# Routing stage of a ConvNet and mixture-of-experts layer: two or four slots for rows on their way to a scatter

## Chip, cores and metric

One core of one Trainium2 chip runs the whole layer in one launch. The metric is the device time of one execution in microseconds (us), the median over runs.

## What is computed

The input is 8 images of 256 channels by 64 x 64 positions, float32. A deformable convolution block with a residual comes first; then every position is a token (65,536 of them, 256 features each) of a top-1 mixture of 8 experts. Routing in the reference, cut to what matters:

```python
x = _ln_t(t).reshape(T, D)                        # normalised token rows
logits = x @ gate_w + gate_b
idx = jnp.argmax(probs, axis=-1)                  # the expert of a token
pos = (jnp.cumsum(one_hot, axis=0) * one_hot).sum(-1) - 1
kept = pos < C                                    # C rows fit an expert
buf = zeros((E, C, D)).at[idx, pos_safe].set(x, mode='drop')
```

The experts then work on `buf`, and each token fetches its row of their result.

## The kernel before, in words

The layer is a sequence of stages, each a function with its own block of engine programs: `conv_features`, `deform`, `resample`, `route`, `experts`, `combine`. A stage begins when all engines have left the one before. The change lies in `route` (from line 1001) alone.

`route` walks over 8 images (n) of 8 chunks (c) of 512 tokens: 64 chunks. For each chunk:

- SyncE (SP, L1105, L1106) loads x1 into one of two slots of `XC`. Load c waits until the gate matmuls of chunk c-2 are done; for c = 0 and c = 1 its count, `n * NCH + max(c - 1, 0)`, asks for all gates of the image before.
- TensorE (PE): `turn` (L1118) transposes the chunk into `psT` (L1123, 8 matmuls), then multiplies by the gate weights into `psG` (L1129, 16 matmuls, called the gate below); `count` (L1133) adds up the one-hot rows (L1136, L1138). `chunks` (L1082) sets the order: turn and gate of the next chunk, then count of this one. `turn` waits for the normalised rows of chunk c-2 (L1120); for c = 0 its count asks for those of the chunk directly before.
- VectorE (DVE): `statistics` of the next chunk (L1201, L1206) runs between the steps of `places` of this chunk (L1232 to L1261); `scales` of the next chunk (L1211, L1213) runs near the end of `places`. L1232 (`LT`) opens a chunk's `places`, L1240 makes the one-hot rows, L1248 (`PO`) needs the count, L1261 writes the destination rows into `IDX`.
- ScalarE (ACT): the square root (L1151), then four activations from `psT` into a slot of `XT`, the normalised rows (L1155).
- GpSimd (POOL): four indirect DMAs scatter `XT` rows to `xe` by `IDX` (L1174). Each adds 16 to the landing semaphore of its slot when its data has landed.

`XT` and `IDX` have two slots. So ACT before it writes `XT` (L1153) and DVE before it writes `IDX` (L1260) wait until the scatters of chunk c-2 have landed:

```python
act.wait_ge(sc_st[c % 2], n * (16 * NT * NCH // 2) + 16 * NT * (c // 2))
```

With NT = 4 a chunk adds 64 to its slot's semaphore. After the last chunk DVE works out tables and token weights (L1288 to L1320), POOL waits for all scatters, and `experts` begins.

Of the kernel before, what the change touches and what calls it, by code (L numbers as in the profile page):

```python
# [13 lines left out]
ALU = mybir.AluOpType  # L14
ACT = mybir.ActivationFunctionType
# [5 lines left out]
U32 = mybir.dt.uint32  # L21

P = 128
# [807 lines left out]
def resample(nc, x, op_w, op_b, ident_d, pix, geo, v_pad, om_raw, sampled, x1, flag):  # L831
# [13 lines left out]
    with ExitStack() as ctx:  # L845
# [17 lines left out]
        ROW = sb("ROW", [P, PT])  # L863
        IDX = sb("IDX", [P, 4, PT], U32)
        WC = sb("WC", [P, 4, PT])
# [43 lines left out]
        def _(pool):  # L909
            fast = pool.value_load(flag, min_val=0, max_val=1)  # L910
            with pool.If(fast < 1):
                with pool.Fori(0, B * TI) as t:
                    with pool.Fori(0, G) as g:
# [3 lines left out]
                        for j in range(NK):  # L917
                            pool.indirect_dma_start(
                                out=GV[:, j], out_offset=None, in_=values,
                                in_offset=bass.IndirectOffsetOnAxis(ap=IDX[:, j // PT, j % PT:j % PT + 1], axis=0)) \  # L920
                                .then_inc(got, 16)
# [5 lines left out]
        def _(dve):  # L927
# [3 lines left out]
            with dve.If(fast < 1):  # L931
                with dve.Fori(0, B * TI) as t:
                    with dve.Fori(0, G) as g:
# [22 lines left out]
                        for j in range(4):  # L956
                            V.tensor_scalar(IDX[:, j], ROW[:], float((j // 2 * WP + j % 2) * G), None, ALU.add)
                            ins = V.tensor_tensor(WC[:, j], FR[:, j // 2, 1], FR[:, j % 2, 0], ALU.mult)
# [42 lines left out]
def route(nc, x1, gate_w, gate_b, cst, xe, CAP, NJ, tables, yrow, wgt, passed):  # L1001


    B, C, HW = x1.shape
# [3 lines left out]
    NT = N // P  # L1008
    NCH = HW // N
    NK = B * NCH  # L1010
    NTOK = NK * NT
    KMAX = CAP // TM
    with ExitStack() as ctx:
        def sb(name, shape, dt=F32):
            return ctx.enter_context(nc.sbuf_tensor(name, shape, dt))
# [4 lines left out]
        def sem(name):  # L1020
            return ctx.enter_context(nc.semaphore(name))
# [11 lines left out]
        own = sb("own", [P, NTOK])  # L1033
        steps = sb("steps", [P, KMAX])
        jota = sb("jota", [P, NJ])
# [4 lines left out]
        STD = sb("p3_STD", [P, NT])  # L1040
        RS = sb("RS", [P, 2, NT])
        NB = sb("NB", [P, 2, NT])
        XT = sb("XT", [P, 2, NT, C])
        LT = sb("LT", [P, NT, E])
        MX = sb("MX", [P, NT])
        EQ = sb("EQ", [P, NT, E])
# [4 lines left out]
        POS = sb("POS", [P, NT])  # L1051
        ROW = sb("ROW", [P, NT])
        KEEP = sb("KEEP", [P, NT])
        IDX = sb("IDX", [P, 2, NT], U32)
        cnt = sb("cnt", [P, E])
        LALL = sb("LALL", [P, NTOK, E])
        OHALL = sb("OHALL", [P, NTOK, E])
# [1 line left out]
        small = sb("small", [P, 8, E])  # L1059
        CMP = sb("CMP", [P, E, KMAX])  # L1060
        JC = sb("JC", [P, NJ, E])
        JT = sb("JT", [P, 4, NJ])
        W1 = sb("W1", [P, NTOK])
        psT = ps("psT", [P, 2, 2, 2, C])
# [5 lines left out]
        t_mm, g_mm, c_mm = sem("t_mm"), sem("g_mm"), sem("c_mm")  # L1070
        st_done, mv_done, std_done, rs_done, nb_done = (sem(n) for n in ("st_done", "mv_done", "p3_std", "rs_done", "nb_done"))
        xt_done, idx_done, pos_step, oh_done = sem("xt_done"), sem("idx_done"), sem("pos_step"), sem("oh_done")
        sc_st = [sem(f"sc_st{i}") for i in range(2)]
        gw_mm, gw_done = sem("gw_mm"), sem("gw_done")
        fin, fin_act = sem("fin"), sem("fin_act")
        block = ctx.enter_context(nc.Block())
# [1 line left out]
        rows = [(gb, gate_b), (rank, cst["rank"]), (ebase, cst["ebase"]), (steps, cst["steps"]), (jota, cst["jota"])]  # L1078
        NC_IN = 16 * (len(consts) + len(rows) + 1)
        DCH = 13  # L1080

        def chunks(eng, front, back):  # L1082

# [61 lines left out]
        @block.scalar  # L1145
        def _(act):
            act.wait_ge(zeroed, 5)
            with act.Fori(0, B) as n:
                for c in range(NCH):
                    act.wait_ge(mv_done, n * (NT * NCH) + NT * (c + 1))  # L1150
                    nc.scalar.activation(STD[:], MV[:, :, 1], ACT.Sqrt, bias=eps[:]).then_inc(std_done, 1)  # L1151
                    act.wait_ge(nb_done, n * NCH + c + 1)
                    act.wait_ge(sc_st[c % 2], n * (16 * NT * NCH // 2) + 16 * NT * (c // 2))  # L1153
                    for t in range(NT):
                        nc.scalar.activation(XT[:, c % 2, t], psT[:, c % 2, t // 2, t % 2], ACT.Identity,  # L1155
                                             bias=NB[:, c % 2, t:t + 1], scale=RS[:, c % 2, t:t + 1]) \
                            .then_inc(xt_done, 1)
            act.wait_ge(fin, 2)
            nc.scalar.activation(LALL[:], LALL[:], ACT.Exp).then_inc(fin_act, 1)

        @block.gpsimd
        def _(pool):
            nc.gpsimd.memset(ones[:], 1.0).then_inc(zeroed, 1)
            nc.gpsimd.memset(ones_b[:], 1.0).then_inc(zeroed, 1)
            nc.gpsimd.memset(eps[:], 1e-5).then_inc(zeroed, 1)
            nc.gpsimd.memset(OH[:], 0.0).then_inc(zeroed, 1)
            nc.gpsimd.memset(cnt[:], 0.0).then_inc(zeroed, 1)
            with pool.Fori(0, B) as n:
                for c in range(NCH):
                    pool.wait_ge(xt_done, n * (NT * NCH) + NT * (c + 1))  # L1170
                    pool.wait_ge(idx_done, n * NCH + c + 1)
                    pool.sem_inc(passed, 1)
                    for t in range(NT):
                        pool.indirect_dma_start(  # L1174
                            out=xe, out_offset=bass.IndirectOffsetOnAxis(ap=IDX[:, c % 2, t:t + 1], axis=0),
                            in_=XT[:, c % 2, t], in_offset=None).then_inc(sc_st[c % 2], 16)
            for s in range(2):
                pool.wait_ge(sc_st[s], 16 * NT * NK // 2)

        @block.vector  # L1180
        def _(dve):
# [9 lines left out]
            V = nc.vector  # L1191
# [24 lines left out]
            def places(n, c, between, beside):  # L1216


                base = n * (DCH * NCH) + DCH * c
                done = [0]  # L1220

                def step(ins):
                    done[0] += 1
                    ins.then_inc(pos_step, 1)
                    if done[0] < 6:
                        next(between, None)
                    dve.wait_ge(pos_step, base + done[0])

                dve.wait_ge(rs_done, n * NCH + c + 1)
                dve.wait_ge(g_mm, n * NCH + c + 1)  # L1230
                tiles = bass.ds(n * (NT * NCH) + NT * c, NT)
                step(V.tensor_tensor(LT[:], psG[:, c % 2, :, :E], per(RS[:, c % 2], NT), ALU.mult))  # L1232
                step(V.tensor_tensor(LT[:], LT[:], over(gb[:], NT), ALU.add))
                V.tensor_copy(LALL[:, tiles], LT[:])
                step(V.tensor_reduce(MX[:], LT[:], AX.X, ALU.max))

                step(V.tensor_tensor(EQ[:], LT[:], per(MX[:], NT), ALU.is_equal))
                step(V.tensor_tensor(EQ[:], EQ[:], over(rank[:], NT), ALU.mult))
                step(V.tensor_reduce(FI[:], EQ[:], AX.X, ALU.max))
                V.tensor_tensor(OH[:, :NT], EQ[:], per(FI[:], NT), ALU.is_equal).then_inc(oh_done, 1)  # L1240
                for _ in between:
                    pass
                dve.wait_ge(oh_done, n * NCH + c + 1)
                V.tensor_copy(OHALL[:, tiles], OH[:, :NT])
                step(V.tensor_tensor(PB[:], OH[:, :NT], over(ebase[:], NT), ALU.mult))
                V.tensor_reduce(ROW[:], PB[:], AX.X, ALU.add)
                dve.wait_ge(c_mm, n * NCH + c + 1)
                step(V.tensor_tensor(PO[:], psC[:, :NT], over(cnt[:], NT), ALU.add))  # L1248
                step(V.tensor_tensor(PO[:], PO[:], OH[:, :NT], ALU.mult))
                V.tensor_tensor(cnt[:], cnt[:], psC[:, NT], ALU.add)  # L1250
                step(V.tensor_reduce(POS[:], PO[:], AX.X, ALU.add))
                beside()
                V.tensor_copy(PALL[:, tiles], POS[:])

                V.tensor_scalar(KEEP[:], POS[:], float(CAP), None, ALU.is_lt)
                step(V.tensor_tensor(ROW[:], ROW[:], own[:, tiles], ALU.subtract))
                step(V.tensor_tensor(ROW[:], ROW[:], POS[:], ALU.add))
                step(V.tensor_tensor(ROW[:], ROW[:], KEEP[:], ALU.mult))
                assert done[0] == DCH
                dve.wait_ge(sc_st[c % 2], n * (16 * NT * NCH // 2) + 16 * NT * (c // 2))  # L1260
                V.tensor_tensor(IDX[:, c % 2], ROW[:], own[:, tiles], ALU.add).then_inc(idx_done, 1)  # L1261

            def image(n, last):
                for c in range(NCH):
# [18 lines left out]
            def last(ins):  # L1283
# [8 lines left out]
            last(V.tensor_scalar(kept, cnt[:], float(CAP), None, ALU.min))  # L1292
            last(V.tensor_tensor(CMP[:], kept.unsqueeze(2).broadcast_to([P, E, KMAX]),
                                 steps[:].unsqueeze(1).broadcast_to([P, E, KMAX]), ALU.is_gt))
            last(V.tensor_reduce(ntile, CMP[:], AX.X, ALU.add))
# [10 lines left out]
            last(V.tensor_scalar(JT[:, 0], JT[:, 0], float(E - 1), None, ALU.min))  # L1306
            last(V.tensor_scalar(JT[:, 1], JT[:, 1], float(KMAX - 1), float(TM), ALU.min, ALU.mult))
            last(V.scalar_tensor_tensor(JT[:, 2], JT[:, 0], float(CAP), JT[:, 1], ALU.mult, ALU.add))
# [290 lines left out]
def combine(nc, x1, ye, ident_d, out, yrow, wgt, flag, passed, HUGE=3.4028234663852886e38):  # L1599
# [7 lines left out]
    with ExitStack() as ctx:  # L1607
# [13 lines left out]
        TEST = sb("TEST", [P, NT, C])  # L1621
        IDX = sb("p5_IDX", [P, 4, NT], U32)
        WS = sb("WS", [P, 4, NT])
# [213 lines left out]
```

## Time and profile before

| | |
|---|---|
| runs shown | 5051.45 us median of 3 (5048.54 to 5057.24) |
| profiled execution: span, first to last instruction | 5047.0 us |
| profiled execution: own time | not listed apart from its span; the median of the runs is 4.45 us above it |
| busy over the span | PE 83%, DVE 55%, ACT 43%, POOL 26% |
| `route`, first to last chunk | about 2,497 to 2,981 us of the span |

Busy times are of one execution. An idle time with an arrow (`[5.01 <-DMA ...]`) is what the engine sat idle before the instruction and what released it. PEclk is the granted TensorE clock as a share of 2.4 GHz.

### The profile page before, as it was taken

The numbers are of one execution on the slowest core, as the hardware profiler recorded it, in microseconds if no ns is written. First come the engines' busy times: TensorE is split into PE (matmuls) and PEld (weight loads), VectorE is DVE, ScalarE is ACT, GpSimd is POOL, SyncE is SP. The second block draws the span as 40 slices with busy tenths as digits, with TensorE's granted clock in tenths as the row PEclk, the third lists the DMA queues.
The fourth block names the chain that finished last, engine by engine and source line by source line (L and its number), as shares of the span: only waits on it lengthen the run. The fifth ranks groups of instructions, "written<-read, shape, count | busy, mean of one in ns | idle before, by whom it ended". The sixth has DMA issues, their size and how long they took to land. (4 is left out here: it accounts for less than half of the span.)

```text
span 5047.0 us, 96713 instructions
## 1 busy us (share of the span) xinstructions
PE 4180.2 (83%) x33202; PEld 3416.3 (68%) x33202; DVE 2782.1 (55%) x5709; ACT 2171.4 (43%) x3576; POOL 1306.8 (26%) x1237
## 2 busy tenths in 40 slices
PE   7898898986388888899877759999999999997323
PEld 5666666664256666666666649999999999996222
DVE  1799999998423333333366665555555555553222
ACT  1355555554212121121122236666666666665222
POOL 0255555555401111111155530000000000001565
PEclk7999999998666667766755559999999999998555
DMA  3455555552377777877544443434444444433777
GB/s 103 130 165 166 163 167 169 173 159 96 91 174 188 192 190 187 195 184 192 140 139 140 140 147 131 156 135 151 137 149 144 142 149 137 155 131 118 256 242 248
DMA packets 529746, 803.76 MB, mean 159 GB/s; under 512 B 51803, under 2 KB 381373, under 8 KB 524341
## 3 DMA queue, kind: packets, MB, share of 16 engines
q1 hardware_dynamic: 421764, 497.21, 33.6%
q0 software_dynamic: 54000, 171.49, 10.3%
q10 hardware_dynamic: 53696, 131.29, 9.0%
q8 instruction: 176, 2.88, 0.3%
q14 instruction: 110, 0.89, 0.1%
HBM read 502.35 MB, written 297.47 MB: 158 GB/s over the span
## 5 line engine op out<-in xcount | busy, mean ns | idle before, releaser
L1537 DVE TENSOR_TENSOR h_split<-HM,h_split 128x512 fp32r<-128x512 f32 x568 | 386.7, 691 | 482.7 <-ACT h_split L1502 482.7
L1440 PE MATMUL psY<-w_split,h_split 128*128 128x256 f32 x2272 | 633.8, 279 | 0.0
L1441 PE MATMUL psY<-w_split,h_split 128*128 128x256 f32 x2272 | 627.8, 276 | 0.0
L1442 PE MATMUL psY<-w_split,h_split 128*128 128x256 f32 x2272 | 627.5, 276 | 0.0
L1520 ACT ACTIVATE HM<-psH,b_sb 128x512 f32<-128x512 f32 x568 | 390.6, 688 | 534.8 <-PE psH L1442 534.8
L435 DVE SCALAR_TENSOR_TENSOR psF<-XL,dw_sb,psF 128x512 f32<-128x512 f32 x768 | 547.1, 747 | 14.7 <-PE psF L397 13.5
L773 PE MATMUL psA<-KT,SEL 96*128 96x96 bf16 (+2 forms) x3072 | 484.4, 325 | 10.4 <-DVE SEL L730 10.3
L665 DVE COPY A<-psA 120x384 f32<-120x384 f32 (+2 forms) x384 | 197.0, 513 | 495.0 <-PE psA L773 494.6
L1427 POOL DMA_DIRECT2D ye<-Y x71 | 54.1, 762 | 1565.7 <-DVE Y L1564 1520.9
L1440 PE MATMUL psH<-x_split,w_split 128*128 128x512 f32 x1136 | 442.4, 389 | 8.2 <-DVE w_split L1537 8.2
L1442 PE MATMUL psH<-x_split,w_split 128*128 128x512 f32 x1136 | 448.5, 395 | 0.0
L1441 PE MATMUL psH<-x_split,w_split 128*128 128x512 f32 x1136 | 446.3, 393 | 0.0
L1441 PEld LDWEIGHTS psY<-w_split,h_split 128*128 128x128 f32 x2272 | 426.8, 188 | 0.0
L1440 PEld LDWEIGHTS psY<-w_split,h_split 128*128 128x128 f32 x2272 | 426.7, 188 | 0.0
L1442 PEld LDWEIGHTS psY<-w_split,h_split 128*128 128x128 f32 x2272 | 426.5, 188 | 0.0
L773 PEld LDWEIGHTS psA<-KT,SEL 96*128 96x128 bf16 x3072 | 333.8, 119 | 115.6 <-DMA opb_sb<-in_op_b 10.6
L397 PE MATMUL psF<-XL,dw_diag 128*128 128x512 f32 x512 | 287.1, 713 | 147.1 <-DVE F L435 140.4
L667 ACT ACTIVATE A<-psA 120x384 f32<-120x384 f32 (+2 forms) x384 | 174.5, 455 | 517.7 <-PE psA L773 516.7
L320 POOL TENSOR_TENSOR RM<-MTX,TENT 128x864 f32<-128x864 f32 (+1 forms) x192 | 372.1, 1968 | 0.0
L1686 PE MATMUL p_psT<-p_ident,YG 128*128 128x128 f32 x512 | 126.0, 427 | 278.1 <-DVEq L1730 278.1
L1502 ACT ACTIVATE h_split<-HM 128x512 fp32r<-128x512 f32 x568 | 345.5, 621 | 0.0
L1537 DVE TENSOR_TENSOR w_split<-w_sb,w_split 128x2048 fp32r<-128x2048 f32 x142 | 319.1, 2289 | 44.1 <-ACT w_split L1508 44.1
(177 smaller groups left out, 8086.8 us busy)
## 6 DMA issues: line engine op xcount, KB each, us to landing
w_sb<-in_w SPq DMA_DIRECT2D x142, 1024.0 KB, 8.2
V<-v_pad SPq DMA_DIRECT2D x880, 96.0 KB
taps_t<-KB SPq DMA_DIRECT2D x64, 768.0 KB, 3.7
KT<-taps_t ACTq DMA_DIRECT2D x144, 288.0 KB, 7.6
xe<-zero ACTq DMA_DIRECT2D x40, 1024.0 KB
p_XR<-xe SPq DMA_DIRECT2D x71, 512.0 KB, 4.7
ye<-Y POOLq DMA_DIRECT2D x71, 512.0 KB, 4.4
X<-in_x SPq DMA_DIRECT2D x64, 512.0 KB, 5.1
```

Source lines behind the costliest of these rows:

```text
L320: nc.gpsimd.tensor_tensor(RM[:, k, :, first:], mtx, ty[:, :, first:], ALU.mult).then_inc(rm_done, 1)
L397: last = nc.tensor.matmul(psF[:, h], dw_diag[:, k, h], XL[:, par, h, RC * c + t // 3:RC * c + t // 3 + RC, t % 3:t % 3 + W], start=(k == 0 ...
L435: nc.vector.scalar_tensor_tensor(out, src, dw_sb[:, h, t:t + 1], acc, ALU.mult, ALU.add) \
L665: nc.vector.tensor_copy(dst, src).then_inc(a_out[1], 1)
L667: nc.scalar.activation(dst, src, ACT.Copy).then_inc(a_out[0], 1)
L773: last = nc.tensor.matmul(psA[:, b % 4, a * size:(a + 1) * size], SEL[:, at:at + P], KT[:, u % 2, :, py:py + BH * (nby - 1) + 1:BH, px::BW ...
L1440: nc.tensor.matmul(out, a[0], b[0], start=start, stop=False)
L1441: nc.tensor.matmul(out, a[0], b[1], start=False, stop=False)
L1442: return nc.tensor.matmul(out, a[1], b[0], start=False, stop=stop)
L1502: nc.scalar.activation(HS[:, 0, m], HM[:, m % HB], ACT.Copy).then_inc(h_high, 1)
L1520: nc.scalar.activation(HM[:, m % HB], psH[:, m % 2], ACT.Relu, bias=B1[:, s, m:m + 1]) \
L1537: return nc.vector.tensor_tensor(part, whole, high, ALU.subtract)
```

## The change

Four slots in turn in place of two for `XT` and `IDX`, and four landing semaphores. ACT and DVE wait for the scatters of chunk c-4 instead of c-2. The order of all work on all engines stays; no instruction is added but two final waits on POOL.

```diff
+    SLOTS = 4
+    assert NCH % SLOTS == 0
-        XT = sb("XT", [P, 2, NT, C])
+        XT = sb("XT", [P, SLOTS, NT, C])
-        IDX = sb("IDX", [P, 2, NT], U32)
+        IDX = sb("IDX", [P, SLOTS, NT], U32)
-        sc_st = [sem(f"sc_st{i}") for i in range(2)]
+        sc_st = [sem(f"sc_st{i}") for i in range(SLOTS)]
+        def scattered(n, c):
+
+            return n * (16 * NT * NCH // SLOTS) + 16 * NT * (c // SLOTS)
@@ scalar
-                    act.wait_ge(sc_st[c % 2], n * (16 * NT * NCH // 2) + 16 * NT * (c // 2))
+                    act.wait_ge(sc_st[c % SLOTS], scattered(n, c))
                     for t in range(NT):
-                        nc.scalar.activation(XT[:, c % 2, t], psT[:, c % 2, t // 2, t % 2], ACT.Identity,
+                        nc.scalar.activation(XT[:, c % SLOTS, t], psT[:, c % 2, t // 2, t % 2], ACT.Identity,
@@ gpsimd
-                            out=xe, out_offset=bass.IndirectOffsetOnAxis(ap=IDX[:, c % 2, t:t + 1], axis=0),
-                            in_=XT[:, c % 2, t], in_offset=None).then_inc(sc_st[c % 2], 16)
-            for s in range(2):
-                pool.wait_ge(sc_st[s], 16 * NT * NK // 2)
+                            out=xe, out_offset=bass.IndirectOffsetOnAxis(ap=IDX[:, c % SLOTS, t:t + 1], axis=0),
+                            in_=XT[:, c % SLOTS, t], in_offset=None).then_inc(sc_st[c % SLOTS], 16)
+            for s in range(SLOTS):
+                pool.wait_ge(sc_st[s], 16 * NT * NK // SLOTS)
@@ vector
-                dve.wait_ge(sc_st[c % 2], n * (16 * NT * NCH // 2) + 16 * NT * (c // 2))
-                V.tensor_tensor(IDX[:, c % 2], ROW[:], own[:, tiles], ALU.add).then_inc(idx_done, 1)
+                dve.wait_ge(sc_st[c % SLOTS], scattered(n, c))
+                V.tensor_tensor(IDX[:, c % SLOTS], ROW[:], own[:, tiles], ALU.add).then_inc(idx_done, 1)
```

## Rows read from the trace of the kernel before

**Rows 1.** Busy time in two stretches: window, length, PE, PEld, DVE, ACT, POOL, PEclk, DMA, GB/s

```profile
2502.00:2512.00 10.00, 10.00 (x54) 10.00 (x54) 7.44 (x47) 4.10 (x10) 1.40 (x2) 0.50 0.36 109
2613.00:2917.00 304.00, 213.77 (x1162) 209.14 (x1161) 193.00 (x1240) 86.56 (x200) 153.42 (x160) 0.50 0.43 139
```

**Rows 2.** Waits of ACT, then of DVE, in 2501 to 2985: total us, times, longest

```profile
ACT XT L1155 <- DMA xe<-XT,IDX: 219.6, 53, 7.3
...
DVE ST L1201 <- PE psT L1123: 67.3, 33, 8.4
DVE PO L1248 <- PE psC L1138: 23.0, 11, 3.2
DVE LT L1232 <- PE psG L1129: 20.9, 7, 3.6
DVE RS L1211 <- ACT p_STD L1151: 13.3, 20, 1.8
```

**Rows 3.** Timeline, image 0, chunks 1 and 2: opening of `places` on DVE

```profile
2509.32 0.19 DVE L1232 TENSOR_TENSOR LT<-psG,RS 128x32 f32<-128x32 f32 x1
...
2514.64 0.19 DVE L1232 TENSOR_TENSOR LT<-psG,RS 128x32 f32<-128x32 f32 x1
```

**Rows 4.** Timeline of the first image boundary, image 0 chunk 6 to image 1 chunk 0

```profile
2539.22 3.42 PE L1129 MATMUL psG<-gw,XC 128*128 128x8 f32 x16
...
2542.81 0.93 SPq L1106 DMA_DIRECT2D XC<-x  x2
...
2543.77 0.16 DVE L1213 SCALAR_TENSOR_TENSOR NB<-MV,RS 128x4 f32<-128x4 f32 x1
...
2544.81 0.19 DVE L1232 TENSOR_TENSOR LT<-psG,RS 128x32 f32<-128x32 f32 x1
...
2549.37 1.93 ACT L1155 ACTIVATE XT<-psT,NB,RS 128x256 f32<-128x256 f32 x4 [6.54 <-DMA xe<-XT,IDX]
...
2551.36 1.97 PE L1123 MATMUL psT<-p_ident,XC 128*128 128x128 f32 x8 [8.58 <-ACT XT L1155]
...
2565.09 0.19 DVE L1232 TENSOR_TENSOR LT<-psG,RS 128x32 f32<-128x32 f32 x1 [3.31 <-PE psG L1129]
```

**Rows 5.** Landing of L1106 loads: the two issued at 2542.8, then all of the stage

```profile
DMA to landing us min/median/max: 4.3/4.8/5.3
...
DMA to landing us min/median/max: 3.6/4.1/5.9
```

**Rows 6.** Timeline of the last image: chunks 0 and 7 on DVE, last scatter, end of DVE

```profile
2926.57 0.19 DVE L1232 TENSOR_TENSOR LT<-psG,RS 128x32 f32<-128x32 f32 x1
...
2969.34 0.19 DVE L1232 TENSOR_TENSOR LT<-psG,RS 128x32 f32<-128x32 f32 x1
...
2980.09 0.96 POOL L1174 DMA_INDIRECT xe<-XT,IDX  x1 [0.30 <-issue]
...
2994.78 0.42 DVE L1320 TENSOR_TENSOR wgt<-W,PALL 128x256 f32<-128x256 f32 x1
```

**Rows 7.** Scatters: all by line (duration min/median/max), then timeline across two chunks

```profile
L1174 POOL DMA_INDIRECT xe<-XT,IDX x256: 954/960/1957, 2510.3 to 2980.1; - x128
...
2514.21 0.96 POOL L1174 DMA_INDIRECT xe<-XT,IDX  x1 [0.30 <-issue]
2515.53 0.96 POOL L1174 DMA_INDIRECT xe<-XT,IDX  x1 [0.36 <-issue]
```

**Rows 8.** The stage `combine`, 4640 to 5040: its traffic and its loads

```profile
DMA packets 46708, 99.74 MB, mean 249 GB/s; under 512 B 6128, under 2 KB 6256, under 8 KB 46704
...
p_XC<-x SPq DMA_DIRECT2D x64, 512.0 KB, 5.0
```

**Rows 9.** Weight loads of 128x128 f32, `route` at clock 0.50, `experts` mostly at full clock

```profile
L1129 PEld LDWEIGHTS psG<-gw,XC 128*128 128x128 f32 x1024 | 226.0, 333 | 21.9 <-DVE OH L1240 21.9
...
L1440 PEld LDWEIGHTS psY<-w_split,h_split 128*128 128x128 f32 x2272 | 426.7, 188 | 0.0
```

## The prediction, made before the changed kernel was run

> **What bounds the stage now.** I read the busy time by stretch first, then the waits of the stage, then the timeline of one image boundary, last the durations of DMAs.
>
> The stage `route` is not limited by a full engine. Over five images PE is busy 213.77 of 304 us, DVE 193.00, POOL 153.42, ACT 86.56, and the DMA engines carry 0.43 of what they could [rows 1]. Chunk 1 of image 0 and chunk 7 of the last image open 62 chunks apart, at 2509.32 and 2969.34 [rows 3, 6], so a chunk takes (2969.34 - 2509.32) / 62 = 7.42 us on average. Where nothing stalls, DVE goes from one opening to the next in 2514.64 - 2509.32 = 5.32 us [rows 3]. The question is what makes 5.32 into 7.42.
>
> The largest wait is ACT's: 219.6 us, 53 times, for scatters to land before it may write `XT` [rows 2]. That is not what the stage loses. ACT has slack, and most of its waiting lies beside DVE and PE work. The loss must be read on DVE, which carries the longest chain: it waits 67.3 us for transposes, 23.0 for counts, 20.9 at `LT` and 13.3 for the square root [rows 2]. Taking these 124.5 us off the 470.6 from the first opening (7.08 us before the second, by the same chain as later ones) to the end of the last chunk leaves at most 5.41 us for each of 64 chunks, which agrees with 5.32.
>
> Most of it sits at the seven image boundaries. The row to see is the transposes at 2551.36, which PE begins after 8.58 us of idling, right when the rows of the last chunk are written: 2549.37 + 1.93 = 2551.30 [rows 4]. Those rows were held 6.54 us by a scatter. DVE has opened chunk 7 at 2544.81 and waits for these transposes, 8.4 us at the longest [rows 2, 4]. Seven boundaries of 8.4 are 58.8 of the 67.3 us.
>
> **The change, part by part.** *ACT's wait for the scatter.* With four slots the rows of chunk c wait for scatters issued two chunks earlier than now. The longest hold was 7.3 us [rows 2]; two chunks at 5.32 are 10.6 us. So I take this wait as gone. What is late next differs by place.
>
> At a boundary: `NB` of chunk 7 ends at 2543.93, the rows can start about 0.2 us later and end at 2546.0, so they no longer decide. The load of the next image's chunk 0 does: it is issued at 2542.81, after the gate of chunk 7, and lands 4.3 us later [rows 4, 5], at 2547.1. PE starts at 2547.1 instead of 2551.36, 4.2 us earlier. All behind it, up to the opening at 2565.09, keeps its length: the one-hot rows, the gate of chunk 0 before the count of chunk 7 (the waits of 23.0), and the 3.3 us ahead of `LT`. Seven boundaries: **29.4 us**. Bounds: a landing of 5.0 us, as loads take in `combine` at 249 GB/s [rows 8], gives 3.6 x 7 = 25; if the load were no limit, the rows at 2546.0 would give 5.3 x 7 = 37.
>
> Inside the images I compare openings with 5.32 us a step. Image 0 from chunk 1 to 7: 2544.81 - 2509.32 = 35.5, against 6 x 5.32 = 31.9, so 3.6 us. Last image: 2969.34 - 2926.57 = 42.8 against 7 x 5.32 = 37.2, so 5.5. Between 2544.81 and 2926.57 lie 381.8 us, seven boundaries, each taken as the first one (2565.09 - 2544.81 = 20.28), and 42 steps; 239.8 / 42 = 5.71, so 0.39 x 42 = 16.4. Sum: **25.5 us**. The idle rows give a little less: 67.3 - 58.8 + 13.3 = 21.8. I take 25.5, since it is counted on the chain itself; the ends are 11 (half of the smaller count comes back as small waits between PE and DVE, which are then both near 5.3 us a chunk) and 28.
>
> *DVE's wait before `IDX`* moves from chunk c-2 to c-4. It shows no idle time of its own among the waits, so it is worth nothing. *POOL* issues the same 256 scatters. A scatter takes 0.96 us after 0.30 of idling, so 1.26 from start to start, and 1.32 across two chunks when its data is ready (2514.21 to 2515.53) [rows 7]: 3 x 1.26 + 1.32 = 5.1 us a chunk, just under 5.32. So POOL follows without becoming the bound, and its landing is no longer waited for. Its two extra final waits cost nothing: the last scatter leaves at 2980.09, while DVE works to 2994.78 + 0.42 [rows 6]; that tail of about 22 us after the last chunk stays and still covers the landing. *SP and PE* issue as before; nothing is moved past them. The larger `XT` and `IDX` are no work.
>
> The sum is 29.4 + 25.5 = 54.9 us. The profiled span of 5047.0 becomes 4992.1; with the 4.45 us by which the median stands above that span, **4997 us**.
>
> **Two rules of the Trainium skill.** The scatters last 954 to 960 ns with one end at 1957 [rows 7], while DVE runs its copies beside them. The Trainium skill, "SBUF — State Buffer", section "Who interferes with whom", says that a DVE copy in a two-port mode shuts GpSimd out of the shared port, so that descriptors of its DMAs wait; a figure there is about 620 ns grown to about 3100. By that rule, denser DVE copies would make the scatters the bound; the trace shows the median untouched. It is the rival that ends slower, below.
>
> PE was busy 10.00 of 10.00 us between 2502 and 2512 and its granted clock stayed at 0.50, which is 1.2 GHz [rows 1]. The Trainium skill, "TensorE: Matmul & The Clock Gate", section "What's actually happening", says that activity releases the lower clock. By that rule a denser stage could be given 2.4 GHz; the trace speaks against it, but it is a rival.
>
> **The rivals.** *Loads come late* (takes the place of the scatter wait). `XC` still has two slots: a load leaves 0.17 us after a gate's end (2539.22 + 3.42 to 2542.81), lands after L, and a transpose of 1.97 and a gate of 3.42 follow before the slot is free [rows 4]; two slots give (L + 5.56) / 2 us a chunk. That passes 5.32 at L = 5.1. Now L is 4.1 in the median, 5.9 at most [rows 5], and in busier `combine` 5.0 [rows 8]. For: traffic rises from 139 GB/s [rows 1] to about 139 x 7.42 / 6.6 = 156, and scatters run more closely beside loads. Against: the rows of `combine`. At L = 6 a chunk takes 5.78, so 57 steps lose 0.46 x 57 = 26, and a boundary gains 2.5 instead of 4.2: 17.5 + 25.5 - 26 = 17 us gained, 5034.
>
> *Scatters become the bound* (slower). If descriptor writing is held by DVE as denser work overlaps, each scatter would grow. It decides from a start-to-start time of 7.42 / 4 = 1.86 us. At the longest scatter seen, 1.957 + 0.30 = 2.26, a chunk takes 9.03 us: 64 x (9.03 - 7.42) = 103 us lost, 5154. Against it: 960 ns is the median though DVE is busy 63% of the time [rows 1, 7].
>
> *The clock rises.* Weight loads take 333 ns here and 188 where the clock is mostly full [rows 9]. At that ratio a boundary's transposes and gate, 1.97 + 3.42, shrink by 2.35 us; seven make 16 us. Inside the images DVE keeps 5.32. That gives 4981.
>
> *It does not do what it says.* If the counts still asked for chunk c-2, nothing would change: 5051. The counts are 128 an image and 64 a use for each of four slots, which is exactly chunk c-4, so I hold this for unlikely.
>
> **How the numbers follow.** A measurement of this kernel can tell about 0.2%, 10 us. Forecast 0.80; late loads 0.09, of which 0.05 end faster by more than 10 us and 0.04 near no change, as L = 6 still gains 17; clock 0.05; no effect 0.02; scatters as bound 0.04. So faster 0.80 + 0.05 + 0.05 = 0.90, same 0.04 + 0.02 = 0.06, slower 0.04. The range goes on the short side to 25 + 11 = 36 us gained, 5015, and on the other to the clock case at 4981, which also takes in 37 + 28 = 65 gained, 4986; I put it at 4980 to 5016, leaving out late loads, no effect and slow scatters, together 0.15.
>
> **What would show it.** Right: ACT's 219.6 us for scatters falls to a few; DVE's wait for transposes falls from 67 to about 30, at about 4.2 a boundary; the waits of 23.0 and 20.9 stay; openings inside an image stand 5.3 apart; boundary transposes begin when the load lands, not after `XT`; the stage is some 55 us shorter and no other stage moves. Wrong: scatters over 0.96 us, loads landing after 5.1 us in the median, PE waiting for DMA inside images, a granted clock other than 0.50, or ACT still held by scatters.

## The result, and the profile after

Four slots made the kernel faster: 4989.78 us median of 4 runs (4986.09 to 5002.75) against 5054.34 for the kernel before in its 4 runs, a ratio of 0.9878 with a 95% interval of 0.9857 to 0.9898. The forecast was 4997, in a range of 4980 to 5016. Line numbers of `route` after the change are 2 to 6 higher (L1123 is L1129, L1155 is L1161, L1232 is L1238).

First the waits of the same stage, which answer to [rows 2], in three answers (ACT, DVE, PE): total us, times, longest.

```profile
ACT p_STD L1157 <- DVE MV L1212: 167.1, 64, 32.3
ACT XT L1161 <- DVE NB L1219: 129.8, 64, 5.0
```
```profile
DVE ST L1207 <- PE psT L1129: 29.7, 8, 4.2
DVE PO L1254 <- PE psC L1144: 22.3, 7, 3.2
DVE LT L1238 <- PE psG L1135: 20.6, 7, 3.5
```
```profile
PE psT L1129 <- DMA XC<-x: 30.1, 7, 4.6
```

ACT's 219.6 us of waiting for scatters are gone; all 64 chunks now wait for `NB`, which is DVE's work. DVE's wait for transposes fell from 67.3 to 29.7 us (31.9 with the wait ahead of the very first chunk, which [rows 2] leaves out too), and its 13.3 us for the square root to 0.4. What stayed are the 22.3 at `PO` and the 20.6 at `LT`, as forecast. New is PE's wait for a load, seven times, once at each image boundary.

Then the first boundary, the same place as [rows 4].

```profile
2538.76 18.00 SPq L1112 DMA_DIRECT2D XC<-x  x4
...
2540.10 1.93 ACT L1161 ACTIVATE XT<-psT,NB,RS 128x256 f32<-128x256 f32 x4 [1.65 <-DVE NB L1219]
...
2540.83 0.19 DVE L1238 TENSOR_TENSOR LT<-psG,RS 128x32 f32<-128x32 f32 x1
...
2542.79 1.96 PE L1129 MATMUL psT<-p_ident,XC 128*128 128x128 f32 x8 [4.01 <-DMA XC<-x]
...
2556.58 0.19 DVE L1238 TENSOR_TENSOR LT<-psG,RS 128x32 f32<-128x32 f32 x1 [3.38 <-PE psG L1135]
```

The rows of chunk 7 start at 2540.10 and end at 2542.03; the load issued at 2538.76 lands later, and PE begins at 2542.79, 4.03 us after the issue. From the opening of chunk 7 to that of the next chunk 0 it is now 2556.58 - 2540.83 = 15.75 us instead of 20.28.

Because the untouched stages differ from one execution to the next (`route` first opened between 2497.6 and 2515.8 us in the profiled executions, and `combine` differed by up to 6 us), the experiments are also read by the length of the stage: from the first opening of `places` to the start of DVE's last instruction there, `wgt`. Before, that is 2994.78 - 2502.24 = 492.5 us [rows 6; the first opening stands 7.08 us ahead of rows 3]. After, by its two lines (duration min/median/max, then first and last start):

```profile
L1238 DVE TENSOR_TENSOR LT<-psG,RS x64: 184/190/193, 2502.1 to 2906.9; 128x32 f32<-128x32 f32 x64
...
L1326 DVE TENSOR_TENSOR wgt<-W,PALL x1: 424/424/424, 2932.3 to 2932.3; 128x256 f32<-128x256 f32 x1
```

That is 430.2 us: 62.3 shorter.

### The profile page after: what moved, and what is told of

It reads as the page before. It is cut to its first block and busy times, and to the rows that moved or that the text cites. A ratio compares the mean times of both kernels' runs of the same rounds, so it can differ in the third digit from the quotient of the medians.

```text
span 4987.6 us, 96714 instructions
## 1 busy us (share of the span) xinstructions
PE 4183.1 (84%) x33202; PEld 3418.8 (69%) x33202; DVE 2777.7 (56%) x5709; ACT 2179.0 (44%) x3576; POOL 1307.4 (26%) x1237
```

## The experiments

**1. Eight slots.** The edit:

```diff
-    SLOTS = 4
+    SLOTS = 8
```

> Eight slots and eight semaphores in place of four. Theory (with four slots no scatter is waited for any more): the same time as four slots, about 4990 us, within 10 us, and the first opening of places to the end of DVE's work in the stage stays at the 430.6 us of four slots. Rival (four slots still wait in part, only less): a further gain of over 10 us, and ACT's waits for scatters would show in the four-slot trace, where none does.

Measured: ratio to the kernel before 0.9887 (0.985 to 0.9924), 5000.84 us. The two lines of the stage:

```profile
L1238 DVE TENSOR_TENSOR LT<-psG,RS x64: 185/190/192, 2515.8 to 2920.1; 128x32 f32<-128x32 f32 x64
...
L1326 DVE TENSOR_TENSOR wgt<-W,PALL x1: 425/425/425, 2945.5 to 2945.5; 128x256 f32<-128x256 f32 x1
```

429.7 us of stage: the same as four slots. The whole time missed the 10 us that I had allowed around 4990 by 0.84. Its profiled execution came to the stage 13.7 us later than the four-slot one, which is why the stage is the sharper reading. Four slots take the whole of the wait.

**2 and 3. One half each.** With four slots for the rows only, DVE still waits for chunk c-2 before `IDX`; with four for the lists only, ACT still does. `nearer` counts the scatters through chunk c-2 on the four semaphores (the lines that give the other buffer two slots again are left out here):

```diff
+        def nearer(n, c):
+            return n * (16 * NT * NCH // SLOTS) + (16 * NT * ((c - 2) // SLOTS + 1) if c >= 2 else 0)
@@ rows four, lists two
-                dve.wait_ge(sc_st[c % SLOTS], scattered(n, c))
+                dve.wait_ge(sc_st[(c - 2) % SLOTS], nearer(n, c))
@@ rows two, lists four
-                    act.wait_ge(sc_st[c % SLOTS], scattered(n, c))
+                    act.wait_ge(sc_st[(c - 2) % SLOTS], nearer(n, c))
```

> Four slots for the normalised rows, two for the index lists: ACT waits for the scatters of chunk c-4, DVE before IDX for those of chunk c-2. Theory (only the wait ahead of the rows cost time; the wait ahead of the lists is covered): about 4990 us as with four of both. In the four-slot trace scatter c-2 starts about 1 us after its list, issues for 4.8 us and lands 2.4 to 4.1 us after its last issue, some 1 to 3 us before list c is written. Rival (the lists' wait was hidden behind the rows' wait and comes up when that goes): DVE stalls by up to 2 us a chunk at the end of places, 5010 to 5050 us.

> The other half: two slots for the rows, four for the lists. Theory: as before the change, about 5050 us, with ACT waiting some 220 us for scatters. Rival (both waits share the loss): half of the gain, about 5020 us.

Measured: rows alone 0.9884 (0.9843 to 0.9925), lists alone 0.9988 (0.9969 to 1.0008). Rows alone, then lists alone with ACT's wait:

```profile
L1242 DVE TENSOR_TENSOR LT<-psG,RS x64: 184/190/193, 2502.8 to 2907.1; 128x32 f32<-128x32 f32 x64
...
L1330 DVE TENSOR_TENSOR wgt<-W,PALL x1: 424/424/424, 2932.5 to 2932.5; 128x256 f32<-128x256 f32 x1
```
```profile
L1242 DVE TENSOR_TENSOR LT<-psG,RS x64: 184/190/193, 2515.3 to 2982.1; 128x32 f32<-128x32 f32 x64
...
L1330 DVE TENSOR_TENSOR wgt<-W,PALL x1: 424/424/424, 3007.5 to 3007.5; 128x256 f32<-128x256 f32 x1
...
ACT XT L1165 <- DMA xe<-XT,IDX: 222.3, 55, 7.2
```

429.7 and 492.2 us of stage, and 4996.14 and 5052.41 us in all. All of the gain is in the rows; the lists' wait is covered in both.

**4 and 5. Where the scatter wait cost time.** ACT is held by c-2 at chunk 7 of each image alone (run 4, shown), and then at all chunks but that one (run 5, where the condition is `c < NCH - 1`):

```diff
-                    act.wait_ge(sc_st[c % SLOTS], scattered(n, c))
+                    if c == NCH - 1:
+                        act.wait_ge(sc_st[(c - 2) % SLOTS], nearer(n, c))
+                    else:
+                        act.wait_ge(sc_st[c % SLOTS], scattered(n, c))
```

> Four slots, but ACT holds the rows of chunk 7 of each image until the scatters of chunk 5 have landed, as two slots would; all other chunks as with four. Theory (a scatter wait costs the chain little inside an image, much ahead of the image boundary): in the four-slot trace that scatter would land 3.5 to 4.3 us after the rows of chunk 7 start, so the next image's transposes begin 2.8 to 3.6 us later; seven boundaries give 20 to 25 us, about 5012 us. Rival (every chunk's wait costs alike): an eighth of the 62 us, so about 4998 us.

> The complement of the run before it: four slots, ACT holds the rows of chunks 0 to 6 until the scatters of chunk c-2 have landed, chunk 7 only for c-4. From the first opening of places to DVE's last work the stage took 492.5 us before the change, 430.2 with four slots, 460.0 with the hold on chunk 7 alone. Theory (the two shares add up, boundary 29.8 and inside 32.6): 430.2 + 32.6 = 463 us of stage, about 5022 us in all. Rival (one late chunk in the image is enough to lose the whole, so the shares overlap): over 475 us of stage, above 5035 us.

Measured: 0.995 (0.993 to 0.9969), 5029.38 us, and 0.9915 (0.9884 to 0.9947), 5013.68 us. Chunk 7 alone, with the line of its first boundary:

```profile
L1245 DVE TENSOR_TENSOR LT<-psG,RS x64: 184/190/193, 2504.8 to 2939.3; 128x32 f32<-128x32 f32 x64
...
L1333 DVE TENSOR_TENSOR wgt<-W,PALL x1: 424/424/424, 2964.8 to 2964.8; 128x256 f32<-128x256 f32 x1
...
2548.20 1.93 ACT L1168 ACTIVATE XT<-psT,NB,RS 128x256 f32<-128x256 f32 x4 [6.89 <-DMA xe<-XT,IDX]
```

All but chunk 7:

```profile
L1245 DVE TENSOR_TENSOR LT<-psG,RS x64: 184/190/192, 2505.4 to 2940.7; 128x32 f32<-128x32 f32 x64
...
L1333 DVE TENSOR_TENSOR wgt<-W,PALL x1: 424/424/424, 2966.2 to 2966.2; 128x256 f32<-128x256 f32 x1
```

460.0 and 460.8 us of stage, so 29.8 and 30.6 us over four slots; together 60.4 of the 62.3. By the stage the shares add up, and one chunk in eight carries half of the loss. The whole times missed what I expected, 5012 and 5022 us, one above and one below: their intervals are 20 and 32 us wide, too wide to tell the halves apart. The hold cost 29.8 / 7 = 4.3 us a boundary where I had expected 2.8 to 3.6. At the first boundary the rows began after 6.89 us of idling instead of the 1.65 with four slots, so the scatter held them for 5.24 us, where I had expected 3.5 to 4.3.

**6, 7 and 8. What is late next.** The counts that bind at a boundary, `max(c - 1, 0)`, ask at c = 0 for chunk c-1 where the slot only needs c-2. Each semaphore gets a start value of one chunk (1, or NT = 4, added by the engine that counts on it), so that the exact count is never negative; all its other waits get the same. Run 6 changes the load, 7 also the waits for rows, 8 also those for one-hot rows (the waits that only move along with the start value are left out here):

```diff
+            pe.sem_inc(g_mm, 1)
-                    sp.wait_ge(g_mm, n * NCH + max(c - 1, 0))
+                    sp.wait_ge(g_mm, n * NCH + c)
@@ run 7
+            act.sem_inc(xt_done, NT)
-                pe.wait_ge(xt_done, n * (NT * NCH) + NT * max(c - 1, 0))
+                pe.wait_ge(xt_done, n * (NT * NCH) + NT * c)
-                dve.wait_ge(xt_done, n * (NT * NCH) + NT * max(c - 1, 0))
+                dve.wait_ge(xt_done, n * (NT * NCH) + NT * c)
@@ run 8
+            dve.sem_inc(oh_done, 1)
-                pe.wait_ge(oh_done, n * NCH + max(c - 1, 0))
+                pe.wait_ge(oh_done, n * NCH + c)
```

> Four slots, and the load of x1 for chunk 0 of an image waits for the gate of chunk 6 before it, which is the last reader of its slot, instead of all gates of that image. Theory (at the boundary the load decides by little, the rows of chunk 7 come next): transposes of the next image start when those rows end, some 0.7 us earlier; seven boundaries give 5 us, about 4985 us, 425 us of stage. Rival (the load alone is the limit): PE's 30.1 us of waiting for loads vanish, about 4960 us.

> As the run before it, and the transposes and scales of chunk 0 wait for the rows of chunk 6 before it, as inside an image, not for those of chunk 7. Theory: transposes follow the count of chunk 6 at once; DVE's wait for transposes (31.9 us in the four-slot stage) falls below 6, the waits at PO (22.3) and LT (20.6) stay; 26 us less than four slots, 404 us of stage, about 4964 us. Rival (the load's two slots hold the transposes anyway): under 10 us gained.

> As the run before it, and the gate of chunk 0 waits for the one-hot rows of chunk 6 before it, not of chunk 7. Theory: the count of chunk 7 no longer stands behind that gate, DVE's wait at PO (22.3 us) goes too; 48 us less than four slots, 382 us of stage, about 4942 us, a version ahead of both kernels. What stays at a boundary is the 3 us ahead of LT, which comes with DVE's jump to the next image and not with any other engine. Rival (the 3 us at LT is a wait for PE's gate, as the profile names it): it goes as well, 20 us more.

Measured: 0.9872 (0.9835 to 0.9909), 0.9842 (0.9808 to 0.9875) and 0.9776 (0.9747 to 0.9805), the last at 4945.32 us. The stage lines, run 6 with PE's wait, run 7 with DVE's longest wait, run 8 with the rows of its first boundary:

```profile
L1239 DVE TENSOR_TENSOR LT<-psG,RS x64: 190/192/193, 2503.5 to 2905.4; 128x32 f32<-128x32 f32 x64
...
L1327 DVE TENSOR_TENSOR wgt<-W,PALL x1: 424/424/424, 2930.9 to 2930.9; 128x256 f32<-128x256 f32 x1
...
PE psT L1130 <- ACT XT L1162: 23.3, 7, 3.5
```
```profile
L1240 DVE TENSOR_TENSOR LT<-psG,RS x64: 189/192/193, 2497.6 to 2876.9; 128x32 f32<-128x32 f32 x64
...
L1328 DVE TENSOR_TENSOR wgt<-W,PALL x1: 424/424/424, 2902.3 to 2902.3; 128x256 f32<-128x256 f32 x1
...
DVE PO L1256 <- PE psC L1145: 22.3, 7, 3.2
```
```profile
L1241 DVE TENSOR_TENSOR LT<-psG,RS x64: 190/192/193, 2511.6 to 2868.3; 128x32 f32<-128x32 f32 x64
...
L1329 DVE TENSOR_TENSOR wgt<-W,PALL x1: 425/425/425, 2893.9 to 2893.9; 128x256 f32<-128x256 f32 x1
...
2550.47 3.42 PE L1136 MATMUL psG<-gw,XC 128*128 128x8 f32 x16
...
2555.99 0.16 DVE L1270 TENSOR_TENSOR IDX<-ROW,own 128x4 uint32<-128x4 f32 x1
...
2556.06 3.42 PE L1136 MATMUL psG<-gw,XC 128*128 128x8 f32 x16
...
2559.67 0.19 DVE L1241 TENSOR_TENSOR LT<-psG,RS 128x32 f32<-128x32 f32 x1 [3.51 <-PE psG L1136]
```

427.4, 404.7 and 382.3 us of stage, against 425, 404 and 382 expected. With the load in time, the rows of chunk 7 take its place (PE waits for ACT seven times); with those out of the way, DVE's wait for transposes is gone and `PO` stays; with the gate no longer held, `PO` goes too. The wait ahead of `LT` stays through all three. In run 6 the boundaries gave the 5 us that I expected; the steps inside the images grew by 2.2 us in all, and no run shows why.

**9. No jump on DVE.** The profile names PE's gate as what ends that wait, since a gate ends shortly before: in run 8 the one that starts at 2556.06 ends at 2559.48. But that is the gate of the next image's chunk 1, and `LT` of chunk 0 asks for the gate before it, which is done at 2550.47 + 3.42 = 2553.89, before DVE ends the image at 2555.99 + 0.16 = 2556.15. From there DVE sits idle for the 3.51 us. What is left is DVE's own turn to the next image: the jump back of its loop and the register work that goes with it. To test that, DVE's images are written out:

```diff
-            if B > 1:
-                with dve.Fori(0, B - 1) as n:
-                    image(n, False)
-            image(B - 1, True)
+            for n in range(B):
+                image(n, n == B - 1)
```

> As the run with all three counts exact, and DVE's program for the eight images is written out without a loop, so that DVE jumps back nowhere in the stage; the work and its order stay. Theory (the 3.4 us ahead of LT at six boundaries come with DVE's jump to the next image, not with PE's gate): six waits of 3.4 us go, 20 us of the 382.3 us of stage, and the steps without register arithmetic get a little shorter, as in the last image (5.13 instead of 5.27 us), up to 8 us more: about 355 to 362 us of stage, 4918 to 4925 us. Rival (LT waits for the gate that ends just before it): the waits stay, 375 to 382 us of stage, 4937 to 4945 us.

Measured: 0.973 (0.9711 to 0.9749), 4916.32 us. The stage, all waits that DVE has left in it, and the busy time of 330 us:

```profile
L1241 DVE TENSOR_TENSOR LT<-psG,RS x64: 189/192/193, 2500.3 to 2828.8; 128x32 f32<-128x32 f32 x64
...
L1327 DVE TENSOR_TENSOR wgt<-W,PALL x1: 424/424/424, 2854.5 to 2854.5; 128x256 f32<-128x256 f32 x1
...
DVE ST L1210 <- PE psT L1130: 1.5, 1, 1.5
DVE PO L1257 <- PE psC L1145: 1.3, 7, 0.2
...
2520.00:2850.00 330.00, 306.21 (x1724) 305.52 (x1724) 302.53 (x1897) 136.76 (x302) 238.26 (x247) 0.50 0.60 191
```

354.2 us of stage, 28.1 less than run 8. The waits ahead of `LT` are gone: they belong to the turn of DVE's loop. The openings of all chunks in the two traces separate the 28.1: from chunk 7 to the next chunk 0, the seven boundaries took 58.2 us in run 8 and 36.0 in run 9, 22.2 less, of which the six waits (3.43 to 3.58) make 21.0; the steps inside the images, shorter without the loop, gave 5.9.

## Why the prediction was right

*The wait goes.* Right: ACT waits for no scatter any more, and eight slots add nothing.

*The boundary term, 29.4 us.* Right in mechanism and in size. The load was next, as said, and decided by little: 2542.79 against rows that ended at 2542.03, where I had 2547.1 against 2546.0 in the older timing. The first boundary gained 20.28 - 15.75 = 4.53 us, more than my 4.2, since the transposes follow the load's issue after 4.03 us instead of the 4.3 us landing of [rows 5]. I had taken all seven as the first. Read from the openings in the two traces they took 137.3 us before and 108.7 after: a gain of 28.6. The last one is the shortest, since DVE turns no loop there; its openings before (to 2926.57 of [rows 6]) and after (to 2870.99, below):

```profile
2909.45 0.19 DVE L1232 TENSOR_TENSOR LT<-psG,RS 128x32 f32<-128x32 f32 x1
```
```profile
2858.04 0.19 DVE L1238 TENSOR_TENSOR LT<-psG,RS 128x32 f32<-128x32 f32 x1
```

That is 17.12 us before and 12.95 after, 4.17 gained. Run 4 took 29.8 us back by the hold on chunk 7 alone.

*The term inside the images, 25.5 us.* Mis-sized, too low: it measured 33.8. I took 5.32 us for an unstalled step from one pair of openings [rows 3]. In image 0 of the changed kernel a step is (2540.83 - 2509.20) / 6 = 5.27; in the last image (the second and the last of these openings), (2906.88 - 2870.99) / 7 = 5.13:

```profile
2509.20 0.19 DVE L1238 TENSOR_TENSOR LT<-psG,RS 128x32 f32<-128x32 f32 x1
...
2870.99 0.19 DVE L1238 TENSOR_TENSOR LT<-psG,RS 128x32 f32<-128x32 f32 x1
...
2906.88 0.19 DVE L1238 TENSOR_TENSOR LT<-psG,RS 128x32 f32<-128x32 f32 x1
```

The six images between take 5.27 a step. Before, they took 5.82 and not my 5.71: seven boundaries at 20.28 are 142.0 us where the trace has 137.3, and the 4.7 us too much were missing from the steps. The three shares come to 3.9 + 23.0 + 6.9 = 33.8 us, not 3.6 + 16.4 + 5.5. So the stage became 62.3 us shorter instead of 54.9, and less than half of it (28.6) sat at the boundaries, where I had put most. 33.8 also lies above the 28 that I gave as its upper end; the sum stayed inside the range since the boundaries came to 28.6 and not to their upper end of 37, which is in part luck.

*Covered work.* Right: the lists' wait costs nothing (run 2), ACT waits for no scatter, and from the last opening to `wgt` DVE takes 25.4 us before and after, so POOL's final waits lengthen no tail in the stage.

*The rivals.* Loads did not come late: their landing went from 4.1 to 4.2 us in the median, with a longest of 5.4, and PE waits for one only at boundaries. The limit of 5.1 us that I gave was not reached; how close it was is not tested. The scatters did not become the bound; their line after, and the landing of the loads:

```profile
L1180 POOL DMA_INDIRECT xe<-XT,IDX x256: 954/960/1958, 2510.2 to 2917.6; - x128
```
```profile
DMA to landing us min/median/max: 3.8/4.2/5.4
```

Scatters denser beside the same DVE copies keep 960 ns. So the lock that the Trainium skill describes ("SBUF — State Buffer", section "Who interferes with whom") shows no cost here; its figure of 620 and 3100 ns stands in another section of that page, "A bandwidth-pool intuition that's wrong (but worth ruling out)".

Nor did the clock rise: in run 9 PE is busy 306 of 330 us and the granted clock is still 0.50, 1.2 GHz. The Trainium skill, "TensorE: Matmul & The Clock Gate", section "What's actually happening", says that activity releases the lower clock; in this stage the trace does not agree.

## What to carry to other kernels

Read a buffer's wait on the engine that carries the longest chain, not on the engine that waits: of ACT's 219.6 us only 62 counted, half of them at seven places. A wait count clamped with `max(c - 1, 0)` inside an outer loop asks for enough, but at each turn of that loop it asks for one step more than the slot needs, and a pipeline of two slots waits there for work that it does not need; a start value on the semaphore makes it exact. Here the exact counts were worth 47.9 us of stage beyond four slots, and DVE's loop written out 28.1 more. When the profile names an engine as what ended a wait, ask which of its instructions the wait's count needs: here the named one was not it. And when one stretch stands for several in a sum, measure the others too: the first boundary was longer than the mean of the seven.

## What the runs showed that was not expected

The turn of DVE's loop to the next image costs 3.3 to 3.6 us, six times in the stage, and the profile shows it as a wait for PE. It begins when the last instruction of the image is done and does not appear between the loop and the last image, where DVE runs on without a jump back. What the engine does in that time no run here settles. The traces hold one pointer: in each of the six gaps of run 8, and of the four-slot kernel, one packet of an instruction queue moves, about 2 us before the gap ends, and at the seventh boundary there is none in that span. For the first gap of run 8, 2556.15 to 2559.67 (packets, MB, share of 16 engines):

```profile
q14 instruction: 1, 0.01, 1.0%
```

Such packets also move inside the images, where DVE does not wait, so that the gap is a wait for DVE's code is a guess and not shown.
